# Window attention in units of two tiles with 64x64 products, and a time mix that divides through a logarithm

### What does this kernel compute?

```python
# window attention: 8 heads of 8 channels, windows of N = 49 tokens, C = 64
qkv = (xw @ qkv_w.T + qkv_b).reshape(B_, N, 3, NH, HD).transpose(2, 0, 3, 1, 4)
attn = einsum('bhnd,bhmd->bhnm', q * SCALE, k) + rpb[rpi].transpose(2, 0, 1)[None]   # + mask if shifted
attn = softmax(attn, axis=-1)
o = einsum('bhnm,bhmd->bhnd', attn, v).transpose(0, 2, 1, 3).reshape(B_, N, C) @ proj_w.T + proj_b
...
# time mix, one step of the recurrence (w, u per channel)
no = maximum(o, u + kt); A = exp(o - no); E = exp(u + kt - no)
y = (A * p + E * vt) / (A * q + E)
no2 = maximum(w + o, kt); A2 = exp(w + o - no2); E2 = exp(kt - no2)
p, q, o = A2 * p + E2 * vt, A2 * q + E2, no2
# after the recurrence
x = x + sigmoid(h @ Wr) * y @ Wo
```

### What does the change do?

Window attention now works in units of two neighbouring tiles (four windows). The scores of a unit are four products of 64 rows by 64 columns, one for each window, into the four quadrants of a two-bank tile; the queries are no longer block-diagonal. Bias, maximum, subtraction, exponential, sum and normalisation take 784 columns at once. The values of both halves come from one 128x128 product instead of two of 64 rows. Weighing uses products with 32 output rows, four of them side by side. The residual addition moves from VectorE to GpSimd. The loops of ScalarE, GpSimd and VectorE in this phase are written out in full; the lags are one to four units. Scores have two buffers (four before), and the transposed probabilities one of two banks (two of one bank before). In the time mix the reciprocal becomes a logarithm and an exponential of its negative on ScalarE, and the last multiplication moves behind the chains of both strips.

```diff
 # window attention
-            qbd = sb("qbd", [128, 2, NW, 128])
-            vexp = sb("vexp", [128, 2, 2, NW, 4, C])
+            qw = sb("qw", [128, 2, NW, C])
+            vexp = sb("vexp", [128, 2, 2, NW, 4, 32])
-            scores = sb("scores", [128, 4, HEADS * WIN])
-            probs = sb("probs", [128, 4, HEADS, C])
-            probsT = sb("probsT", [128, 2, 512])
+            scores = sb("scores", [128, 2, 2, STRIP])
+            probs = sb("probs", [128, 4, 2, HEADS, C])
+            probsT = sb("probsT", [128, 2, 4, 2, WIN])
...
-            LAG_E, LAG_N, LAG_T, LAG_V = 1, 2, 4, 5
+            LAG_E, LAG_N, LAG_T, LAG_V = 1, 1, 3, 4
...
+                def values(c, r):
+                    need(pe, vexp_made, 2 * c + r)
+                    for w in range(4):
+                        mm = pe.matmul(VP[:, w * 128:(w + 1) * 128], yw[:, 4 * r + w, :], part("wv"),
+                                       start=True, stop=True)
+                    mm.then_inc(v_made, 1)
+                def score(c, par, v):
+                    for x in range(2):
+                        w = 2 * v + x
+                        for h in range(2):
+                            rows = slice(h * C, (h + 1) * C)
+                            mm = pe.matmul(S[x * C:(x + 1) * C, h, 0:STRIP], qw[rows, par, w, :],
+                                           kexp[rows, par, :, w * WIN:(w + 1) * WIN], start=True, stop=True)
+                    mm.then_inc(scored, 1)
+                def turn(c, v):
+                    n = c * UNITS + v
+                    need(pe, normed, n + 1)
+                    need(pe, turned_out, n)
+                    for h in range(2):
+                        for k in range(4):
+                            mm = pe.transpose(T[:, h, k * 128:(k + 1) * 128],
+                                              probs[:, v, h, 2 * k:2 * k + 2, :].rearrange("p e k -> p (e k)"),
+                                              base("ident"))
+                    mm.then_inc(turned, 1)
+                def weigh(c, par, v):
...
+                    need(pe, turned_out, n + 1)
+                    for x in range(2):
+                        w = 2 * v + x
+                        for j in range(2):
+                            for h in range(2):
+                                for kk in range(2):
+                                    k = 2 * kk + j
+                                    at = h * C + kk * 32
+                                    mm = pe.matmul(OP[at:at + 32, w * WIN:(w + 1) * WIN], vexp[:, par, h, w, k, :],
+                                                   probsT[:, h, k, x, :], start=(j == 0), stop=(j == 1))
+                    mm.then_inc(pv_made, 1)
...
+                # a slot of TensorE: turn(v - 3), score(v), weigh(v - 4), then
+                # v = 0: project, v = 1: keys and queries, v = 2 and 3: values
...
+                def evacuate(n):
                     act.wait_ge(turned, n + 1)
+                    need(act, pv_made, n)
+                    act.activation(probsT[:, :, :, :, :].rearrange("p s k x q -> p (s k x) q"),
+                                   T[:, :, :].rearrange("p s (k q) -> p (s k) q", q=C)[:, :, 0:WIN],
+                                   ACT.Copy).then_inc(turned_out, 1)
...
+                for n in range(N + UNITS):
+                    c, v = divmod(n, UNITS)
+                    if v == 0 and c >= 2:
+                        out(c - 2)
+                    if v == 1 and c >= 2:
+                        land(c - 2)
+                    if 0 <= n - LAG_E < N:
+                        expo(n - LAG_E)
+                    if 0 <= n - LAG_T < N:
+                        evacuate(n - LAG_T)
+                    if c + 1 < CHUNKS:
+                        if v == 0:
+                            stage(c + 1)
+                        if v >= 2:
+                            expand(c + 1, range(4 * (v - 2), 4 * (v - 1)))
...
+                # GpSimd: shift(n), norm(n - 1); residual(c - 2) once a strip
+                # VectorE: add_bias(n), maximum(n), total(n - 1), inverse(n - 1)
...
 # time mix
-                act.preload_act_table(ACT.Exp)
+                act.preload_act_table_set("natural_log_exp_and_others")
...
+                    for u in range(2):
+                        c = it * 2 + u
+                        act.wait_ge(divisor, c + 1)
+                        act.activation(e2[:, u, :], a2[:, u, :], ACT.Ln).then_inc(logged, 1)
+                        act.wait_ge(logged, c + 1)
+                        act.activation(e2[:, u, :], e2[:, u, :], ACT.Exp, scale=-1.0).then_inc(inverted, 1)
...
                     dve.wait_ge(scanned, c + 1)
+                    dve.wait_ge(summed, c + 2)
                     dve.tensor_copy(p[:, 1 - u, 0:1], p[:, u, STRIP:STRIP + 1]).then_inc(step, 1)
...
-                    chained(dve.reciprocal(e2[:, u, :], a2[:, u, :]), 7)
-                    dve.wait_ge(summed, c + 3)
-                    chained(dve.tensor_tensor(mixed[:, u, :], m[:, u, :], e2[:, u, :], ALU.mult), 8)
+                def divide(c, u):
+                    dve.wait_ge(summed, c + 3)
+                    dve.wait_ge(inverted, c + 1)
+                    dve.tensor_tensor(mixed[:, u, :], m[:, u, :], e2[:, u, :], ALU.mult).then_inc(ready, 1)
```

More of the change, by code:

```diff
@@ L284, in window_attention, with need, strip @@
             T = ps("T", [128, 2, 512])
[L285 to L291, removed]
-            block = ctx.enter_context(nc.Block())
-            NB = CHUNKS // 2
-            LAG_E, LAG_N, LAG_T, LAG_V = 1, 2, 4, 5
-            SCALE = HD ** -0.5
-            def chunk_cols(c):
-                return pick(c * STRIP, STRIP)
+            (loaded, masks_loaded, zeroed, staged, k_made, q_made, v_made, kexp_made, q_out, vexp_made, scored, biased,
+             maxed, shifted, exped, summed, inverted, normed, turned, turned_out, pv_made, o_out, projected, added,
+             set_up, residual_done) = (
+                sem(n) for n in ("loaded", "masks_loaded", "zeroed", "staged", "k_made", "q_made", "v_made", "kexp_made",
+                                 "q_out", "vexp_made", "scored", "biased", "maxed", "shifted", "exped", "summed",
+                                 "inverted", "normed", "turned", "turned_out", "pv_made", "o_out", "projected", "added",
+                                 "set_up", "residual_done"))
+            block = ctx.enter_context(nc.Block())
+            def need(eng, s, count):
+                if not isinstance(count, int) or count > 0:
+                    eng.wait_ge(s, count)
+            def strip(t, c):
+                return t[:, c * STRIP:(c + 1) * STRIP]
             @block.sync
@@ new lines, in project, with slot @@
+                def project(c):
+                    need(pe, o_out, c + 1)
+                    need(pe, q_out, min(c + 3, CHUNKS) if isinstance(c, int) else c + 3)
+                    pe.matmul(QP[:, 0:STRIP], part("wp"), osb[:, :], start=True, stop=True).then_inc(projected, 1)
+                def slot(c, par, v, first=False, last=False, tail=False):
+                    before = v - LAG_T
+                    if not tail:
+                        may_score(c, v)
+                    if before >= 0:
+                        if not tail:
+                            turn(c, before)
+                    elif not first:
+                        turn(c - 1, before % UNITS)
+                    if not tail:
+                        score(c, par, v)
+                    if not first:
+                        weigh(c - 1, 1 - par, v)
+                    if v == 0 and not first and (not isinstance(c, int) or c >= 2):
+                        project(c - 2)
+                    if v == 1 and not last and not tail:
+                        keys_queries(c + 1)
+                    if v >= 2 and not last and not tail:
+                        values(c + 1, v - 2)
@@ L310, in _, with body @@
+                def body(c0, first=False, last=False):
+                    for par in range(2):
+                        for v in range(UNITS):
+                            slot(c0 + par, par, v, first=first and par == 0, last=last and par == 1)
                 pe.wait_ge(loaded, 32)
                 pe.wait_ge(zeroed, 4)
[L313 to L398, removed]
@@ L405, in _ @@
                 body(0, first=True)
-                with pe.Fori(1, NB - 1) as m:
+                with pe.Fori(1, CHUNKS // 2 - 1) as m:
                     body(m * 2)
-                body((NB - 1) * 2, last=True)
-                for w in range(LAG_V + 3):
-                    slot(CHUNKS, 0, w, tail=True)
+                body(CHUNKS - 2, last=True)
+                for v in range(UNITS):
+                    slot(CHUNKS, 0, v, tail=True)
+                project(CHUNKS - 1)
             @block.scalar
@@ L433, in expo @@
-                def expo(c, w):
-                    n = c * NW + w
+                        if h == HEADS - 1:
```

(181 more changed lines are left out.)

119 lines of the change are left out of this document (50 added, 69 removed).

### What does the profiler show before the change?

How to read it: one execution, slowest core, us unless ns; L and a number is a source line. 1 busy time by engine, 2 the same in 40 slices (tenths; PEclk the granted TensorE clock), 3 DMA queues, 4 the chain that set the end, 5 groups by cost and what they waited for, 6 DMA issues and landing times. The chain is left out here.

```text
span 5670.8 us, 89641 instructions
## 1 busy us (share of the span) xinstructions
PE 4965.2 (88%) x30428; PEld 2523.9 (45%) x30428; DVE 3765.0 (66%) x6738; ACT 2961.8 (52%) x5087; POOL 1140.4 (20%) x1252
## 2 busy tenths in 40 slices
PE   8899998899999979999999999869999994233987
PEld 3667674376767333444444444333333332111333
DVE  7677775567777455555555554467777778888853
ACT  6566666656666654445545445524444464222565
POOL 0466661056666000000000000000000002332300
PEclk9999999999999978999999999979999997666999
DMA  0000000000000000000000000000000000000001
GB/s 15 4 0 0 0 0 2 8 1 0 0 0 1 2 3 1 1 1 1 1 1 1 1 1 1 2 15 1 1 1 1 1 1 2 0 0 0 2 17 46
DMA packets 2555, 19.13 MB, mean 3 GB/s; under 512 B 258, under 2 KB 1154, under 8 KB 1794
## 3 DMA queue, kind: packets, MB, share of 16 engines
q1 hardware_dynamic: 2306, 15.91, 0.7%
HBM read 9.48 MB, written 6.42 MB: 3 GB/s over the span
## 5 line engine op out<-in xcount | busy, mean ns | idle before, releaser
L1055 DVE TENSOR_REDUCE att_best<-att_W 128x2 f32<-128x896 f32 x700 | 765.0, 1093 | 488.9 <-PE att_W L890 480.2
L990 ACT ACTIVATE att_probs<-att_S 128x896 f32<-128x896 f32 x700 | 604.1, 915 | 531.0 <-PE att_S L902 531.0
L913 PE MATMUL att_OM<-att_probs,att_keys 128*64 128x448 f32 x2800 | 603.2, 552 | 0.0
L902 PE MATMUL att_S<-att_q,Y 64*128 64x448 f32 x2800 | 586.4, 538 | 0.0
L497 POOL TENSOR_TENSOR wa_scores<-wa_scores,wa_stat 128x392 f32<-128x392 f32 x512 | 458.9, 896 | 579.9 <-DVE wa_stat L574 579.9
L569 DVE TENSOR_TENSOR wa_scores<-wa_S,wa_bias 128x392 f32<-128x392 f32 x512 | 286.4, 559 | 393.0 <-PE wa_S L338 389.2
L437 ACT ACTIVATE wa_probs<-wa_scores 128x392 f32<-128x392 f32 x512 | 280.5, 548 | 369.8 <-POOL wa_scores L497 369.8
L338 PE MATMUL wa_S<-wa_kexp,wa_qbd 128*128 128x392 f32 x1024 | 463.3, 534 | 1.1 <-DVE wa_scores L569 0.6
L502 POOL TENSOR_TENSOR wa_probs<-wa_probs,wa_stat 128x392 f32<-128x392 f32 x512 | 435.4, 851 | 0.0
L1324 PE MATMUL moe_H<-Y,c_moe 64*128 64x392 f32 x2048 | 408.0, 517 | 0.1
L1344 PE MATMUL moe_O<-moe_g,c_moe 128*64 128x392 f32 x2048 | 393.3, 505 | 0.0
(11 more groups left out here) (289 smaller groups left out, 8487.0 us busy)
## 6 DMA issues: line engine op xcount, KB each, us to landing
out<-X SPq DMA_DIRECT2D x1, 6272.0 KB, 16.2
c_rt<-in_routed SPq DMA_DIRECT2D x1, 2290.0 KB
c_moe<-in_moe SPq DMA_DIRECT2D x1, 2060.0 KB
Y<-in_patches SPq DMA_DIRECT2D x1, 1568.0 KB, 8.0
wa_kexp<-in_masks SPq DMA_DIRECT2D x1, 588.0 KB, 4.9
c_wa<-in_swin SPq DMA_DIRECT2D x2, 230.0 KB
c_base<-in_base SPq DMA_DIRECT2D x1, 457.0 KB, 3.0
wa_bias<-in_rpb SPq DMA_DIRECT2D x2, 196.0 KB
```

The lines of the kernel that those rows point to most:

```text
L902: mm = pe.matmul(S[:, t % 2, h, 0:QG], y[rows, c0:c0 + 128], q[rows, g % RING, :], start=True, stop=True)
L913: mm = pe.matmul(OM[h * C:(h + 1) * C, g % 2, 0:QG], keys[:, g // GROUPS % 2, k, h * C:(h + 1) * C], probs[:, t % 4, h, :], start=(k == 0) ...
L990: act.activation(probs[:, t % 4, :, :], S[:, t % 2, :, 0:QG], ACT.Exp).then_inc(exped, 1)
L1055: dve.tensor_reduce(best[:, v % 2, :, kg], W[:, :, 0:QG], AX, ALU.max).then_inc(reduced, 1)
```

### How fast was the old version?

| | |
|---|---|
| time, median of 3 runs | 5673.39 us (5667.63 to 5673.43) |
| profiled execution: time, span | 5672.56 us, 5670.8 us |
| busy share TensorE / VectorE / ScalarE / GpSimd | 88% / 66% / 52% / 20% |
| TensorE weight loads, beside its products | 45% |
| granted TensorE clock, mean | 0.935 |
| instructions | 89,641 |

### Did it help?

Faster: a run takes 4.4% less time than it did.

The changed kernel takes 5421.72 us (median of 4 runs, 5419.78 to 5425.05), the kernel before 5673.41 us (median of 4): a ratio of 0.9558, 95% interval 0.9544 to 0.9572, or 252 us less. 5250 us was forecast, with a range of 5130 to 5430 us.

What follows compares the result with a forecast made beforehand. The prediction took TensorE to bound both attention phases, with other engines binding after the change. From 5673 us it subtracted 371 us for attention and 61 us for the time mix, giving 5241 us; it predicted 5250 us, range 5130 to 5430 us.

Steps and rivals of the forecast that it cites:

- 61 forecast: Time mix: VectorE loses 83 us of reciprocals, less the exposed logarithms and exponentials, leaving 61 us saved.
- 371 forecast: Attention: 5.8 us saved a strip, times 64, makes 371 us.
- TensorE's program set the strip before: Both attention phases before the change: TensorE bounds them, its work filling the whole period of 22.1 us a strip.
- the prediction's sum of 22.0 us a strip: Attention before: TensorE's 15.7 us of tile work, 4.0 us of values and 2.3 us of further products a strip.
- four 64x64 products run at once: Attention scores: if four quadrant products overlap, a unit of two tiles costs 0.76 us of scores.
- One after another: Strongest opposing case: quadrants run serially, scores 3.04 us a unit, strip 23.4 us, kernel 5695 us; chance of slower 0.04.
- TensorE's own work would be 14.3 us a strip: Attention after: four units of 2.5 us, 2.3 us of products and 2.0 us of values make 14.3 us.
- the other engines would bind then: Attention after: GpSimd at 13.6 us a strip plus residual, and ScalarE's key expansions holding up evacuations, become the limit.
- the estimate of 16.3 us a strip: Attention after: estimated strip time with the other engines binding, 5.8 us less than before.
- imperfect hand-overs: Between four nearly balanced engines, they make somewhat above 5241 us likelier than below; 5250 us predicted.
- GpSimd was overrated: Attention after: GpSimd's 784-column operations should take 1.7 us, twice 851 ns, 13.6 us a strip plus the residual.
- the 22 us of exposed waiting: Time mix: second logarithm and exponential of each pair stay exposed, at most 1.4 us, sixteen times.

### Why was the prediction right on the side and short on the size?

The kernel gained 252 us where 423 were forecast. The time mix gave 88 us (61 forecast), attention 164 us (371 forecast). The two errors go opposite ways: with only the 61 us forecast for the time mix the kernel would have taken 5449 us, outside the range. The time of 5421.7 us, 8 us under the upper end, is in the range by that luck.

For what follows: a strip is four slots of TensorE's fixed program. In each slot it transposes one unit, makes the scores of another, weighs the values with a third, and makes one further product. Evacuation is ScalarE's copy of the transposes out of their bank.

**That TensorE's program set the strip before was right.** It had 388 of 400 us busy. Taking only half the values' products from the kernel before made it 114 us faster (5557.1 us), where TensorE's records alone had said 115. In the prediction's sum of 22.0 us a strip one term is off: weighing is counted at its length, 0.67 us, where the next product started 0.60 us later (508.72 and 509.32 us). That is some 0.6 us a strip too much, and 0.7 us of waits (12.1 us in the window) are left out, so the sum fits the period all the same.

**That four 64x64 products run at once was right.** Eight records of about 0.5 us end within 0.89 us, and a unit's scores take 0.82 us from start to start. One after another they would take 3.04 us, the prediction's estimate from 0.76 us for one 392-column product. The Trainium skill, TensorEngine Tiling (Array Packing), section Theoretical Speedup, gives up to twofold for each dimension of 64 or less. The trace agrees, with 3.7 of a possible 4. Against two whole products, 1.41 us, it is 1.7 times, since the block-diagonal form already did two windows in a product.

**That TensorE's own work would be 14.3 us a strip was right.** With the clock at 1.00 and the keys expanded first it was busy 330 of 400 us, 13.8 us of a strip of 16.7 us.

**That the other engines would bind then was right in kind; the step that failed is the estimate of 16.3 us a strip, where 19.5 us were measured by the starts of the strips (19.3 us by the count of units).** The estimate put 2.0 us of waits on top of TensorE's 14.3 us, for ScalarE's two blocks of key expansion holding up the evacuations, and nothing for the clock. Of the 19.5 us TensorE waited 4.3 us (87.7 us in the window) and was busy 15.2 us, 1.4 us more than at a clock of 1.00. The prediction did name imperfect hand-overs, but put only 9 us on them, from 5241 to 5250 us. The wait for evacuations that the estimate had in mind came to 12.1 us in 33 waits, 0.6 us a strip. What it left out are three things that stand in the order of the programs:

- The first slot of a strip waits for all expanded keys before it transposes, although only its scores need them: 40.9 us in 21 waits, 1.9 us each.
- The keys' product waits for VectorE's copy of the tokens, issued behind the values of the first unit: 23.4 us in 20 waits, 1.2 us each. With that copy moved ahead alone, the changed kernel took 5343.1 us, 79 us less.
- Behind the first wait TensorE's clock falls, in one strip to 0.52 for 3.3 us, so that transposes and scores of that slot took 3.3 us and not 1.8 us; it did not fall as far in every strip. With the wait filled by unused products alone, the clock stayed at 1.00 and the kernel took 5366.5 us, 55 us less in spite of the added work. The Trainium skill, TensorE: Matmul & The Clock Gate, Part 1, says that the default state is throttled and that activity releases the throttle. The trace agrees, with 0.52 behind the idle stretch and 1.00 where it was filled.

**The main cause of the shortfall is the place of the key expansion in ScalarE's program.** With the expansion moved ahead of the same slot's exponential and evacuation, and nothing else changed, the changed kernel took 5249.7 us in one run, 172 us less: the wait and the fall of the clock both went, and the strip came down to 16.8 us. That this is near the estimate of 16.3 us is in part chance: what is left there are other waits than the estimate's, 24.4 us of the window for VectorE's copy of the tokens and 12.7 us for its copies of the values among them. VectorE, for which the prediction made no sum, was the strongest rival at 82% busy; its work was the same in that run, and it was then busy 95% of the time.

**The main cause of the gain in attention is work taken from TensorE: of about 8 us a strip taken away, 2.6 us came out as time, and the rest went into waits and a slower clock.** Values in one product alone brought 114 us when put into the kernel before. Scores in quadrants are worth 53 us on top: with them alone undone the changed kernel took 5474.9 us. Together that is 167 us beside the 164 us of attention, although the two were tried on different kernels. By the starts, scores went from 6.1 to 3.3 us a strip, weighing from 4.8 to 2.0 us and values from 4.0 to 2.3 us: the packing of the scores, one of the two largest cuts, mostly bought idle time. The Trainium skill, TensorEngine Tiling (Array Packing), section PSUM Bottleneck, warns that evacuation may become the limit once packing speeds up TensorE. Here it was ScalarE's order of work, not its load (255 of 400 us).

**GpSimd was overrated:** 1.50 and 1.52 us an operation at 784 columns, not 1.7 us, and 266 of 400 us busy.

**The time mix was underrated by 27 us.** The rows of one pair after the change, from the timeline of all engines:

```profile
4710.25 0.57 DVE L1563 SCALAR_TENSOR_TENSOR mix_a<-mix_er,mix_a 128x392 f32<-128x392 f32 x1
4710.73 0.56 DVE L1570 TENSOR_TENSOR mix_mixed<-mix_m,mix_e 128x392 f32<-128x392 f32 x1
4710.85 0.53 ACT L1490 ACTIVATE mix_e<-mix_a 128x392 f32<-128x392 f32 x1 [4.20 <-DVE mix_a L1563]
4711.41 0.53 ACT L1492 ACTIVATE mix_e<-mix_e 128x392 f32<-128x392 f32 x1
...
4712.04 0.57 DVE L1570 TENSOR_TENSOR mix_mixed<-mix_m,mix_e 128x392 f32<-128x392 f32 x1 [0.75 <-ACT mix_e L1492]
```

Logarithm and exponential take 0.53 us each, and the first strip's multiplication covers half of the second's pair: 0.75 us stay exposed, 12 us in 16 pairs, where 22 were allowed. Nor did VectorE's idle time in the stage grow by those 12 us: it was 59 us before and 61 us after, while 11 us of waits on semaphore steps of its own behind the old multiplication went. Its busy time fell by 88 us, from 447 to 359 us, 83 us of them the reciprocals. So the term that was too large is the 22 us of exposed waiting. The time mix put alone into the kernel before gave the same 88 us.

What stays open: how much the two reorderings give together, and the share of the 32-row weighing and of the 784-column operations; neither was tried alone. Nor was a TensorE program in which the first slot's transposes do not wait for the keys.

### What carries over to other kernels?

Once a packed engine stops being the limit, what its work cost before says little about what a further cut is worth (53 us here, where 180 were expected): look for the slot in which it waits, and for the instruction of the other engine, in program order, that releases it. Here moving eight instructions a strip was worth as much as the whole attention part of the change. A wait in front of work that does not need what is waited for, like the transposes behind the keys, is worth a look of its own, the more so if a clock falls behind it.

### What did the hardware show that was not expected?

- Behind 1.9 us without a product TensorE's granted clock was 0.52 for 3.3 us in the strip shown; with that time filled by products that nobody uses, it stayed at 1.00 and the kernel was 55 us faster. With the keys expanded first, it was 0.99 in the window 200 to 760 us, against 0.92 in the changed kernel.
- GpSimd's operations with a broadcast operand went from 0.85 us at 392 columns to 1.52 us at 784: less than double. If the time is linear in the columns, about 0.18 us of an operation is fixed, an estimate from these two sizes.
- VectorE's copy of 392 columns into the window layout took 0.32 us in the kernel before, 0.96 us in most strips of the changed one, and 0.72 us when moved ahead. The rows, one strip of each (the kernel before, the changed one, the copy moved ahead):

```profile
510.87 0.32 DVE L537 COPY wa_yw<-Y 128x392 f32 x1
510.92 0.96 POOL L497 TENSOR_TENSOR wa_scores<-wa_scores,wa_stat 128x392 f32<-128x392 f32 x1 [0.87 <-DVE wa_stat L574]
...
507.26 1.52 POOL L506 TENSOR_TENSOR wa_probs<-wa_probs,wa_stat 128x784 f32<-128x784 f32 x1
508.04 0.96 DVE L540 COPY wa_yw<-Y 128x392 f32<-128x392 f32 x1
...
514.56 1.50 POOL L500 TENSOR_TENSOR wa_scores<-wa_scores,wa_stat 128x784 f32<-128x784 f32 x1 [0.85 <-DVE wa_stat L574]
515.56 0.72 DVE L540 COPY wa_yw<-Y 128x392 f32<-128x392 f32 x1
```

The copy that starts while a GpSimd operation runs ends 0.22 us after that operation does (508.78 and 509.00, 516.06 and 516.28), whatever its own start; at 156.6 us in the changed kernel, with no GpSimd operation running, it took 0.36 us. Where the copy starts first, as in the kernel before, it keeps its 0.32 us, and GpSimd's operation takes 0.96 us and not 0.84 us. So in these rows the later of the two waits for the earlier. What the kernel would gain if the copy never met such an operation was not tried.
